# Neighbour sums from gathered rows, with the live pairs found by a neighbour list

**Profile.** How to read it: one execution, slowest core, us unless ns; L and a number is a source line. 1 busy time by engine, 2 the same in 40 slices (tenths; PEclk the granted TensorE clock), 3 DMA queues, 4 the chain that set the end, 5 groups by cost and what they waited for, 6 DMA issues and landing times.

```text
span 307.5 us, 3277 instructions; the slowest of 8 cores (299.4 to 307.5 us)
## 1 busy us (share of the span) xinstructions
PE 202.9 (66%) x1176; PEld 101.4 (33%) x1176; DVE 196.5 (64%) x431; ACT 96.6 (31%) x144; POOL 171.0 (56%) x121
## 2 busy tenths in 40 slices
PE   0006999996004999087029929999998869956960
PEld 0002344432002445042014515443546727712310
DVE  4663439992005897080039826778769999999954
ACT  1007889566000400000000003026607543525441
POOL 2888888988687988888881730301003354453420
PEclk9999999999555999659756768999999969997976
DMA  6999999994001998000039897700013212120101
GB/s 160 270 311 306 306 333 304 316 318 127 1 2 17 321 295 260 1 1 1 1 82 320 189 179 329 267 7 1 3 50 93 71 36 66 36 68 34 35 4 70
DMA packets 13309, 43.01 MB, mean 140 GB/s; under 512 B 3685, under 2 KB 3810, under 8 KB 9570
## 3 DMA queue, kind: packets, MB, share of 16 engines
q1 hardware_dynamic: 9266, 32.59, 33.2%
q0 software_dynamic: 4016, 10.10, 13.8%
HBM read 42.06 MB, written 0.52 MB: 138 GB/s over the span
## 4 chain that ended last, share of the span: by engine, by line
POOL 41%; DVE 33%; issue 13%; DMA 9%; ACT 1%; PE 1%; DVEq 0%; SPq 0%; POOLq 0%
POOL adj_e L401 40%; DMA early<-in_adj,e_idx 4%; DVE g L1348 4%; DVE g L1340 4%; DVE stats L1359 3%; DVE mv L1352 3%; DVE mv L1355 3%; DMA stage<-in_adj_t,l_idx 3%; DVE stage L1336 2%; DVE tail L955 1%; DVE s_list L988 1%; DMA adj_e<-in_adj,flat 1%; DVE mv L1367 1%; DVE mv L1362 1%; POOL xj L410 1%
## 5 line engine op out<-in xcount | busy, mean ns | idle before, releaser
L401 POOL DMA_INDIRECT adj_e<-in_adj,flat x80 | 123.6, 1545 | 30.9 <-issue 26.2
L442 PE MATMUL bank<-xs,at 128*128 128x512 f16 x512 | 126.1, 404 | 4.9 <-ACT at L754 2.7
L442 PEld LDWEIGHTS bank<-xs,at 128*128 128x128 fp8e4 x512 | 51.6, 104 | 71.4 <-issue 24.4
L431 POOL TENSOR_TENSOR xs<-g,xs 128x512 f16<-128x512 f32 x15 | 19.6, 1307 | 52.2 <-ACT g L849 32.6
L775 ACT COPY g<-bank 128x512 f32<-128x512 f32 x16 | 8.8, 598 | 93.5 <-PE bank L442 93.5
L1021 DVE TENSOR_TENSOR order<-pair_f 125x16 f32<-125x16 f32 (+1 forms) x3 | 0.6, 187 | 55.5 <-DMA adj_e<-in_adj,flat 55.5
L475 PE MATMUL bank<-e_tot,other_row 125*125 125x1 f32 x6 | 1.7, 359 | 47.3 <-DVE e_tot L1027 24.8
L759 ACT ACTIVATE at<-stage 128x2048 fp8e4<-128x2048 f32 x15 | 28.6, 1908 | 11.6 <-DMA stage<-in_adj_t 11.6
L567 PE MATMUL bank<-xs,stage 128*128 128x512 f16 x96 | 26.7, 427 | 4.5 <-ACT xs L845 2.1
L561 PE MATMUL bank<-scratch,s_list 128*128 128x256 f16 x192 | 23.4, 283 | 0.9 <-ACT g L775 0.9
L561 PEld LDWEIGHTS bank<-scratch,s_list 128*128 128x128 fp8e4 x192 | 19.4, 102 | 5.4 <-ACT g L775 1.2
(11 more groups left out here) (226 smaller groups left out, 278.6 us busy)
## 6 DMA issues: line engine op xcount, KB each, us to landing
stage<-in_adj_t SPq DMA_DIRECT2D x18, 1024.0 KB, 10.9
tail<-in_x SPq DMA_DIRECT2D x16, 256.0 KB, 2.7
g<-in_x SPq DMA_DIRECT2D x6, 512.0 KB, 12.1
stage<-in_adj SPq DMA_DIRECT2D x2, 1024.0 KB, 9.6
adj_e<-in_adj,flat POOLq DMA_INDIRECT x80, 6.5
wt<-in_wq_t SPq DMA_DIRECT2D x1, 1024.0 KB
wt<-in_wk_t SPq DMA_DIRECT2D x1, 1024.0 KB
g<-in_x SPq DMA_DIRECT2D x1, 768.0 KB, 7.6
```

The costliest lines, as they stand in the source:

```text
L401: pool.indirect_dma_start(adj_e[0:EP, k:k + 1], None, adj_flat, bass.IndirectOffsetOnAxis(ap=u32(flat[0:EP, k:k + 1]), axis=0),).then_inc( ...
L431: pool.tensor_tensor(u16(1, t), g[:, t, :], u16(0, t), ALU.subtract).then_inc(u_split, 1)
L442: last = pe.matmul(bank[:, b, :], at_blk(I, J), xpart(k, J), start=(J == 0 and k == 0), stop=(J == NT - 1 and k == 1))
```

**Old kernel.**

| what | value |
|---|---|
| median of 3 runs | 310.54 us (309.68 to 311.42) |
| profiled execution, its own time | 309.69 us |
| its span, slowest core | 307.5 us |
| TensorE busy | 202.9 us (66%) |
| VectorE busy | 196.5 us (64%) |
| GpSimd busy | 171.0 us (56%) |
| ScalarE busy | 96.6 us (31%) |
| DMA moved | 43.01 MB, mean 140 GB/s |

**Computes.**

```python
# x (2048, 512); adj (2048, 2048) of 0 and 1, ones on the diagonal, density 0.000976562 beside it
# layer 0: attention over the neighbours of each row, 10000 drawn pairs (sub, obj)
q = (x[sub] @ Wq.T + bq).reshape(-1, HEADS, DK)
k = (x[obj] @ Wk.T + bk).reshape(-1, HEADS, DK)
att = ((q * k).sum(-1) / np.sqrt(DK)).T
scores = jnp.zeros((HEADS, n, n)).at[:, sub, obj].set(att)
scores = jnp.where((1.0 - adj).astype(bool)[None], -jnp.inf, scores)
scores = scores.at[:, di, di].set(1e-07)
x = _layernorm(x + (softmax(scores, axis=2).sum(axis=0) / HEADS) @ x)
# layer 1
a = (adj + adj.T) * 0.5 + eye
dinv = jnp.sum(a, axis=1) ** -0.5
x = _layernorm(x + adj @ (dinv[:, None] * a * dinv[None, :]) @ x)
```

**Change tried.** The neighbours of a row are found by VectorE's `max_index`, which returns the places of up to 8 ones in a row of the adjacency; eight ones behind the row stand for "none" and point to rows of zeros. x rows of the first two neighbours are gathered for every row; further neighbours of a tile are packed in one more gather. TensorE adds the three with identity and spreading matrices. The list of own columns is taken from the same neighbour lists, and each gather brings a row and a column of the adjacency together. For the live pairs, each group of 500 pairs is compared with the neighbour table by two matmuls whose result is zero on a match, and `max_index` finds the zeros. All rows are computed as if there were no live pair; for the live ones the difference is formed apart and added to the final product. Diagonals and stacked adjacency come from the host side as inputs. A fallback for inputs that do not fit is changed too; these inputs do not take it.

```diff
-    for n, (k0, k1) in enumerate(E_BATCHES):
-        for k in range(k0, k1):
-            pool.indirect_dma_start(adj_e[0:EP, k:k + 1], None, adj_flat,
-                                    bass.IndirectOffsetOnAxis(ap=u32(flat[0:EP, k:k + 1]), axis=0),
-                                    ).then_inc(adj_e_in[n], 16)
+    def find(J):                         # VectorE, 16 times
+        dve.wait_ge(cut, J + 1)
+        dve.max_index(nbr_u[:, J, :], eights[:, 0, :], stage[:, J % NS, :]).then_inc(found, 1)
+    def gather_list(k):                  # GpSimd, 6 times, rows of 2 * N floats
+        pool.indirect_dma_start(lbuf[:, LIST_BUF[k], :], None, adj_both,
+                                bass.IndirectOffsetOnAxis(ap=u32(idx), axis=0),
+                                bounds_check=N - 1, oob_is_err=False).then_inc(l_in[k], 16)
+    def gather_x(t):                     # GpSimd, 16 times
+        for s in range(DIRECT):
+            pool.indirect_dma_start(gbuf[:, k, s, :], None, x_pad,
+                                    bass.IndirectOffsetOnAxis(ap=u32(nbr_u[:, t, s:s + 1]), axis=0),
+                                    ).then_inc(g_in[k], 16)
+        pool.wait_ge(rest_idx, batch_of[t] + 1)
+        pool.indirect_dma_start(gbuf[:, k, DIRECT, :], None, x_pad,
+                                bass.IndirectOffsetOnAxis(ap=u32(rest_i[:, t:t + 1]), axis=0),
+                                bounds_check=N - 1, oob_is_err=False).then_inc(g_in[k], 16)
-    def adj_x(I, J, b):                  # TensorE, 256 times
-        for k in range(2):
-            last = pe.matmul(bank[:, b, :], at_blk(I, J), xpart(k, J),
-                             start=(J == 0 and k == 0), stop=(J == NT - 1 and k == 1))
+    def row_sums(t):                     # TensorE, 16 times
+        for s in range(DIRECT):
+            pe.matmul(bank[:, 2 + t % 2, :], ident[:], gbuf[:, k, s, :], start=(s == 0), stop=False)
+        pe.matmul(bank[:, 2 + t % 2, :], spread[:, t % 4, :], gbuf[:, k, DIRECT, :],
+                  start=False, stop=True).then_inc(s_mm, 1)
+    def match(q):                        # TensorE, 20 times
+        pe.matmul(bank[:, 4 + q % 2, 0:QN], key_l[0:65, q, :], key_r[0:65, :], start=True, stop=False)
+        pe.matmul(bank[:, 4 + q % 2, 0:QN], l16[:], sgn[:, q, :], start=False, stop=True).then_inc(d_mm, 1)
+    def match(q):                        # VectorE, 20 times
+        dve.wait_ge(d_mm, q + 1)
+        dve.max_index(hit_u[:, q, :], eights[:, 1, :], bank[:, 4 + q % 2, 0:QN + SLOTS]).then_inc(hit_set, 1)
+    # neighbours of the edge rows: 8 gathers on GpSimd, summed on TensorE
+    for s in range(SLOTS):
+        pe.matmul(bank[:, 5, :], ident[:], ge[:, s, :], start=(s == 0), stop=(s == SLOTS - 1))
+    # VectorE, after the 16 tiles
+    for q in range(QP):
+        match(q)
+        if q in (2, 6, 10):
+            add_rows(8 + q // 4)
+        if q in (4, 8, 12):
+            evict(q // 4 - 1)
+    live_counts()
...
+    edge_weights()
+    norm_vars(2)
+    edge_norms()
+    norm_scales(2)
+    edge_change()
+    add_rows(15)
+    # TensorE: the patch of the live pairs, among the products with u
+    for b in range(OT):
+        for kw, ku in ((0, DU_HI), (1, DU_HI), (0, DU_LO)):
+            pe.matmul(bank[:, b, :], we16[:, kw, blk(b)], d16[:, ku, :], start=False, stop=False)
+        for ku in (DX_HI, DX_LO):
+            pe.matmul(bank[:, b, :], own_hot[:, blk(b)], d16[:, ku, :], start=False, stop=False)
```

More of the change, by code:

```diff
@@ L75, in gnn_residual_kernel @@
[L75 to L79, removed]
+        NS = 4
+        SW = N + SLOTS
+        NG = 3
+        LG = 8
+        v32 = sb("v32", [P, NT, D], F32)
+        stage = sb("stage", [P, NS, SW], F32)
+        lbuf = sb("lbuf", [P, 2, 2 * N], F32)
+        own8 = sb("own8", [P, OT, N], F8)
+        a8 = sb("a8", [P, 2, N], F8)
@@ new lines, in gnn_residual_kernel @@
+        fin_mv = sb("fin_mv", [P, OT, 8], F32)
+        blk = lambda t: slice(t * P, (t + 1) * P)
+        u32 = lambda ap: ap.bitcast(U32)
+        row = lambda k: rows[:, k, :]
+        Q_, RATIO, EPSQ, ROOT, RINV, T1, T2, U_FACTOR, DIAG_W, VAR, SCL, NB = range(12)
+        ec = lambda k: e_sm[:, k:k + 1]
+        (PID, V_, I1, J_, FV, EMPTY, MULT, SAME, W1, W2, W3, CNT, E_DEG, E_ROOT, E_DINV, E_TMP, E_Q, E_RATIO, E_EPS,
+         E_UF, I0, J0) = range(22)
+        flat = stage[:].rearrange("p s n -> p (s n)")
@@ L211, in gnn_residual_kernel @@
         iota_set = sem("iota_set")
+        cleared = sem("cleared")
         consts = sem("consts")
[L213 to L231, removed]
+        keys_set = sem("keys_set")
+        cut = sem("cut")
+        found = sem("found")
+        cast = sem("cast")
+        col_mm = sem("col_mm")
+        sgn_mm = sem("sgn_mm")
+        sgn_out = sem("sgn_out")
+        at_mm = sem("at_mm")
+        at_out = sem("at_out")
+        summed = sem("summed")
+        c2_set = sem("c2_set")
+        place_mm = sem("place_mm")
+        hpad_set = sem("hpad_set")
+        rest_mm = sem("rest_mm")
+        rest_idx = sem("rest_idx")
+        spread_set = sem("spread_set")
+        s_mm = sem("s_mm")
+        v_set = sem("v_set")
         list_deg = sem("list_deg")
@@ new lines, in load_x @@
+            def load_x(c):
+                sp.dma_start(v32[:, 2 * c:2 * c + 2, :], x_tiles[:, 2 * c:2 * c + 2, :]).then_inc(x_in[c], 16)
+            for J in range(OT):
+                load_tile(J)
+            sp.wait_ge(pairs_clear, 1)
+            for part in (0, 32):
+                sp.dma_start(pair_i[part:part + QP], pairs.rearrange("(q n) c -> q n c", q=QP)).then_inc(pairs_in, 16)
+            sp.dma_start(roll_t[:], roll).then_inc(roll_in, 16)
+            sp.dma_start(diag_t[:], diag).then_inc(diag_in, 16)
@@ new lines, in _ @@
+            for J in range(OT, NS):
+                load_tile(J)
+                sp.dma_start(lbuf[:, 0, (J - OT) * N:(J - OT + 1) * N], adj2[blk(J - OT), 1, :]).then_inc(l_in[J - OT], 16)
+            for J in range(NS, NT):
+                load_tile(J)
+                if J >= GATHER_LAG and J % 2 == 0:
+                    load_x((J - GATHER_LAG) // 2)
+            for c in range((NT - GATHER_LAG) // 2, NT // 2):
+                load_x(c)
+            sp.wait_ge(cast, NT)
+            sp.wait_ge(found, NT)
@@ new lines, in _ @@
+            cut_diag(1)
+            for k in range(NG):
+                pool.memset(gbuf[:, k, DIRECT, :], 0.0).then_inc(cleared, 1)
+            for J in range(OT, NT):
+                cut_diag(J)
+                if J in GATHER_AT:
+                    gather_list(GATHER_AT[J])
+                if J >= GATHER_LAG:
+                    gather_x(J - GATHER_LAG)
+            gather_x(10)
+            gather_x(11)
+            split_w(0)
+            gather_x(12)
+            split_w(1)
+            gather_x(13)
@@ L433, in _ @@
[L433 to L436 removed]
+            gather_x(15)
+            split_w(4)
+            pool.wait_ge(nbr_set, 1)
+            pool.wait_ge(w_mm, NT // 2)
+            for s in range(SLOTS):
+                pool.indirect_dma_start(ge[:, s, :], None, x_pad,
+                                        bass.IndirectOffsetOnAxis(ap=u32(e_nbr[:, s:s + 1]), axis=0),
+                                        ).then_inc(ge_in, 16)
@@ L566, in y_part, with column_sums @@
-            def y_part(b, t, kw, ku):
-                return pe.matmul(bank[:, b, :], w16[:, kw, t, blk(b)], u16(ku, t), start=(t == 0 and kw == 0 and ku == 0),
-                                 stop=(t == NT - 1 and ku == 1))
+            def column_sums(J):
+                pe.wait_ge(cast, J + 1)
+                tile = own8[:, J, :] if J < OT else a8[:, J % 2, :]
+                for j in range(NT):
+                    last = pe.matmul(bank[:, 4, j:j + 1], tile[:, blk(j)], ones_h[:, 0:1],
+                                     start=(J == 0 and j == 0), stop=(J == NT - 1), skip_group_check=True)
+                last.then_inc(col_mm, 1)
@@ new lines, in rest_places, with rest_lists @@
+            def rest_places(n):
+                t0, t1 = BATCHES[n]
+                pe.wait_ge(c2_set, n + 1)
+                pe.matmul(bank[:, 5, t0:t1], tri[:], c2[:, t0:t1], start=True, stop=True).then_inc(place_mm, 1)
+            def rest_lists(n):
+                t0, t1 = BATCHES[n]
+                pe.wait_ge(hpad_set, n + 1)
+                for t in range(t0, t1):
+                    for k in range(REST):
+                        at = REST - 1 - k
+                        last = pe.matmul(bank[:, 5, NT + 2 * t:NT + 2 * t + 2], hpad[:, t - t0, at:at + P],
+                                         payload[:, t - t0, k, :], start=(k == 0), stop=(k == REST - 1))
+                last.then_inc(rest_mm, 1)
@@ new lines, in own_weights @@
+            def own_weights(n):
+                if n == 0:
+                    pe.wait_ge(r_set, 1)
+                    pe.wait_ge(at_out, NT // 2)
+                if n >= 2:
+                    pe.wait_ge(w_out, n - 1)
```

(172 more changed lines are left out.)

1748 lines of the change are left out of this document (818 added, 930 removed).

**After the run.** Slower: a run takes 2.0% more time than it did.

The changed kernel takes 316.75 us (median of 10 runs, 315.07 to 318.83), the kernel before 310.75 us beside it (10 runs, 309.68 to 312.13). The ratio is 1.0197 with a 95% interval of 1.0161 to 1.0233: slower, by about 6 us, where 283 us and a clear gain were forecast. In some executions a few cores run at a lower granted clock than the others and end later; in the two profiles read here these are cores 0 and 1 before and cores 6 and 7 after, and the slowest core, core 4 in both, is not among them.

What follows compares the result with a forecast made beforehand. The prediction took DMA traffic to bound the first stage, with VectorE's work beside it, and a serial edge chain to bound the rest: 130 + 153 = 283 us, range 260 to 314.

Steps and rivals of the forecast that it cites:

- The search on VectorE: First stage, per adjacency tile: one VectorE pass, priced as the 128x2048 sums at 2.3 us; 16 searches 37 us.
- the rival that it takes two passes: First stage: search 4.6 us a tile, VectorE sets some 163 us, end 316 us; chance of slower by over 0.5% 0.17.
- Its 163 us for the stage: First stage if each search takes two passes, 4.6 us a tile: VectorE sets its length at some 163 us.
- VectorE's 95: First stage, VectorE's work: 16 searches 37 us, 8 sums 18, 8 row passes near 15, small operations 25; fits beside DMA.
- The bytes: First stage, until the last tile is searched: 36 to 38 MB at 305 GB/s, about 122 us.
- The end of the first stage, at about 130 us: First stage: DMA about 122 us with VectorE's work fitting beside it, so it ends near 130 us instead of 159.
- The rest, 153 us: After the first stage, matches to output: about 145 to 155 us, as long as before, since the edge chain stays serial.

**Why the prediction was wrong.**

It forecast 283 us in two parts: a first stage that ends at 130 us instead of 159, and a rest of 153 us. The kernel takes 316.75 us.

- **The search on VectorE** was taken as one pass of 2.3 us with nothing to go by but a sum of that width. It measured 2.29 us, 16 times. Right, and the rival that it takes two passes, which would have given almost the measured total of 316 us, is excluded: 316 us came about in another way. Its 163 us for the stage did not follow from the forecast's own terms either: 37 us more on VectorE's 95 make 132.
- **The bytes.** 36 to 38 MB until the last search, at 305 GB/s: 122 us. The rates of the slices add up to 36.9 MB by 134 us, a mean of 276 GB/s. The amount was right, the rate 10% high, and the step from 122 to 130 us was given no term. With the preparation of the pair keys moved two tiles later, which closed a hole in the loads, the kernel took 313.18 us, 3.6 us less, so this term was not the one that decided.
- **The end of the first stage, at about 130 us, is the step that failed.** It took the stage as the larger of the DMA time and VectorE's busy time, with the row tiles "beside it". VectorE's work was sized right (95 us; measured 101.0 us up to 161 us). The landing of the x gathers, TensorE's products of the row tiles (38.5 us before the last search ends) and the order in which the engines wait for one another had no term at all. The last search ended at 160.9 us, 31 us later, and that is nearly the whole miss of 34 us; the other 3 are 0.5 us in the rest and 2.4 us between the slowest span and the median time. The stage is neither DMA nor busy time at its end: from 130 to 160 us DMA has a share of 0.20, and VectorE is busy for 17.8 us of 30.
- **The rest, 153 us,** measured 153.5 us. Many parts of that sum were guesses, so this is better than it deserved, but the reading behind it held: the edge chain stays serial and is as long as before (148.6 us).

The main cause of the measured outcome: the 80 gathers that set the first stage before (41% of the chain) were replaced by a loop over row tiles that is as long. Each row tile is gathered by GpSimd, multiplied in float32 by TensorE and added by VectorE, and the diagonals and searches of later adjacency tiles stand in the same in-order queues. VectorE waited 37.5 us and GpSimd 42.7 us for these products between 60 and 161 us. In the chain that ended last one x gather takes 29.3 us to land (94.7 to 124.0 us; 27.3 to 30.2 us on the eight cores); the 37 us from there to the end of the last search go through TensorE and VectorE alone, one after the other, with row passes 10.5 and 16.8 us apart, the longer one with 5.8 us of list weights in it. With the x gathers of tiles 3 to 9 and two of three products of tiles 0 to 7 left out, the last search started at 136.8 us instead of 158.6 and the kernel took 295.45 us, with everything behind it unchanged in length (154.5 us). Either one left out alone gave 14 us (302.9 and 302.3 us), both 21; the last search came 13.4, 11.5 and 21.8 us earlier. These are single runs. With the row tiles moved behind the searches the last search came at 122.4 us, and nearly all of it was given back: the kernel took 315.81 us. On cores 2 to 5 the searches gained 29 to 39 us there and the rest grew by 27 to 31 us.

The double-length list rows are the largest single part that a run shows. Without their six gathers the kernel took 295.03 us (one run) and TensorE no longer waited for any x gather to land, 15.3 us before; with them one x gather took 29.3 us to land. GpSimd issues both kinds, in order. The Trainium skill, "DMA: Bandwidth & Descriptors", section "SWDGE vs HWDGE vs iDMA", says that each DMA engine takes turns between its internal queues, and that GpSimd's transfers and SyncE's are fed to different ones. No run here tells a wait behind the list rows in GpSimd's own queue from one beside the tile loads: without the list rows the x gathers came in time, but the tile loads, which SyncE issues, took 11.1 us instead of 24.9 us to land as well, and 8.6 MB less were moved.

What TensorE's clock costs was not separated. In the changed kernel the granted clock was 0.50 from 84 to 92 us, the lower of its two levels (1.2 instead of 2.4 GHz), and 0.62 to 0.66 on average from 100 to 160 us; a row tile's products took 5.5 us there. Ahead of the fall, in the ten slices to 79 us, TensorE was busy for at most six tenths of a slice. With the row tiles moved behind the searches all eight took 2.9 us each on a core with a granted clock of 1.00. By these rows the three row tiles in the last part of the chain would be some 8 us shorter at that pace, an estimate. But the granted clock alone does not tell the pace: the first row tile, at 1.00, had

```profile
75.53 3.54 PE L577 MATMUL bank<-gbuf,ident 128*128 128x512 f32 x4
78.91 1.02 PE L578 MATMUL bank<-gbuf,spread 128*128 128x512 f32 x2
```

1.8 us for each of the first two products and 1.0 us for the third. With the two products left out, the one that stayed took 2.05 to 2.08 us at 1.00, so the 14 us of that run did not come from faster products. The forecast took 0.9 us a float32 product from the kernel before, and only for its projections.

Why slower and not equal: the first stage ends 2.0 us later than before and the rest is 4.9 us longer. One VectorE instruction in the rest was held for some 6 us on every core (see the last section); that this makes up the 4.9 us is argued from its place on the chain, not tested.

**What to carry to other kernels.**

Don't size a stage by the larger of its DMA time and its busiest engine when its work goes round through several in-order queues: write down one turn (issue, landing, product, pass), count the buffers that let turns overlap, and look what else stands in those queues behind a wait. Give the time from a gather's issue to its landing a term of its own, taken beside the other transfers of that stretch: here it was 29 us where the shortest x gather took 3.4 us. A buffer ring of three with two turns of prefetch left one tile of slack here, and one gather of 29 us used it up. And before work is moved out of such a loop, ask where it goes: serial work that leaves a stage without being shortened is paid at the other end, here 29 to 39 us gained and 27 to 31 us given back.

**What the runs showed of the hardware.**

A VectorE instruction can be held for as long as GpSimd's tensor instructions run one after another. Timeline of core 4 of the changed kernel:

```profile
248.37 7.20 DVE L1223 TENSOR_TENSOR stage<-score,ident 128x1024 f32<-128x1024 f32 x1
248.89 4.48 POOL L478 TENSOR_TENSOR lbuf<-v,lbuf 128x512 f16<-128x512 f32 x4
...
253.34 1.14 POOL L473 TENSOR_TENSOR w<-w_f,w 128x512 f16<-128x512 f32 x1
```

A product of 1024 columns took 1.23 us in the kernel before on all eight cores; this one took 7.20 us, and it ends 1.1 us after the five GpSimd instructions that began under it. It was the same on cores 0 and 2. On the other five it is the instruction ahead, of eight columns, that took 5.7 to 6.2 us (0.17 us on core 4), while this one took 1.23 us: on core 5 GpSimd's four began at 244.48 us, 0.5 us after that instruction. On all eight cores the VectorE instruction that was under way when they began was held. The Trainium skill, "SBUF — State Buffer", section "Who interferes with whom", says that a VectorE instruction with two SBUF inputs contends with a GpSimd instruction that reads SBUF, and that whoever issues first gets the shared ports while the other fully blocks. Core 4's instruction has two SBUF inputs, and the trace agrees that the two contend (6.0 us more). On who waits it differs: VectorE's instruction began 0.5 us ahead of GpSimd's first and was the one held, for the whole run of five (5.6 us) and not for one. Core 5's instruction of eight columns has one tensor input and was held as long.
